# Two of eight gate/up weight chunks made ternary inside the token loop, PE entering the FFN without a barrier, and the FFN's x loaded behind the last fill of round 15

## The edit

```diff
-    SPLIT = [(8, 0)] * 6 + [(4, 4)] * 7 + [(8, 0), (4, 4), (8, 0)]   # (sums, conversions)
+    SPLIT = ([(0, 9)] * 5 + [(4, 5)] * 6 + [(2, 7)] * 3 + [(2, 0)] +  # (conversions, sums)
+             [(8, 0)] * 2)
+    EARLY = 16
 def sp_attn(e):
+        def pieces(t):          # fill p waits until piece p - 4 is summed or clipped
...
         for t in range(NT):     # xres as before, then pieces(t)
...
+            pieces(t)
+        e.wait_ge(rq_evac, NT + 1)
+        for t in range(4):
+            e.dma_start(out=XQ[:, t, :, :]..., in_=xq_scr[t, :, :]).then_inc(xqf_in[t], 16)
+        pieces(NT)
 def pe_attn(e):                 # the sums over the partitions, in round 4 and round 14
-                if t == 5:
+                if t == DOWN_T:
                     e.wait_ge(abs_sum, 1)
                     e.matmul(pb[7][:, 288:289], onesf[:, :], stt[:, 0:1], ...)
+                if t == GU_T:
+                    e.wait_ge(abs_sum, 2)
+                    e.matmul(pb[7][:, 289:291], onesf[:, :], stt[:, 1:3], ...)
-        e.wait_ge(abs_sum, 2)
-        e.matmul(pb[4][:, 0:2], onesf[:, :], stt[:, 1:3], ...).then_inc(abs_tot, 1)
 def dve_attn(e):
+            if t == GU_T:
+                e.wait_ge(abs_done, 96)
+                e.reduce_sum(stt[:, 1:2], absS[:, 32:64], axis=AX.X)
+                e.reduce_sum(stt[:, 2:3], absS[:, 64:96], axis=AX.X).then_inc(abs_sum, 1)
...
             if prev:
-                wd_clips(t - 1, 2, 4)        # was between k_copy and the gate product m1
...
+                if not now:
+                    clips(t, 0, 2)
                 o_copy(0, k)
+                if now:
+                    clips(t, 0, 2)
                 o_copy(1, k)
+            if not now:
+                clips(t, 2, 8)
             if now:
                 pt_copy(t, 2)
-                wd_clips(t, 0, 1)
+                clips(t, 2, 3)
...
                 r_copy(0, t)
+                clips(t, 3, 4)
                 pt_copy(t, 3)
                 r_copy(1, t)
-                wd_clips(t, 1, 2)
+                clips(t, 4, 6)
...
                 rq_copy(pb[7], t + 2, t + 2 if nxt else None, nxt, True)
+                clips(t, 6, 8)
 def act_attn(e):
                 exps(t, 1)
-                piece(t, 0), piece(t, 1)
+                pieces(t, 0, 2)
                 values_copy(t, 0)
...
                 exps(t, 3)
-                piece(t, 2), piece(t, 3), piece(t, 4)
+                pieces(t, 2, 5)
                 values_copy(t, 2)
-                piece(t, 5)
+                pieces(t, 5, 6)
                 values_copy(t, 3)
-                piece(t, 6), piece(t, 7)
+                pieces(t, 6, 9)
+        pieces(NT, 0, 8)
 def pool_attn(e):
-        e.wait_ge(o_out[0], 16 * 8)
-        e.wait_ge(o_out[1], 16 * 8)
 def sp_ffn(e):
+        e.wait_ge(o_out[0], 16 * 8)
+        e.wait_ge(o_out[1], 16 * 8)
         e.dma_start(out=outb[:, :], in_=outb_in[:, :]).then_inc(outb_ready, 16)
-        for t in range(4): (the four loads of XQ)
-        for idx in range(64):
+        for idx in range(EARLY, 64):
 def act_ffn(e):
-        for idx in range(8):
-            round_slab(idx)
         for nt in range(8):
             for t in range(GRP):
-                if nt < 7:
+                silu(t, nt)
+                if nt < 6:
                     for q in range(8 * t // 3, 8 * (t + 1) // 3):
-                        round_slab(8 * nt + 8 + q)
-                silu(t, nt)
+                        round_slab(8 * nt + EARLY + q)
 def dve_ffn(e):                 # the same turn: gated(t, nt), then the clips of chunk nt + 2
 def tensor_program(e):
         stage_end(e, pe_done)
-        stage_start(e, 2)
         pe_ffn(e)
```

More of the change, by code:

```diff
@@ L532, in build_nc @@
     abs_sum = sem("abs_sum")
-    abs_tot = sem("abs_tot")
     wd_scale = sem("wd_scale")
@@ L585, in s_view, with piece_kind @@
             "p (b h j) -> p h b j", b=2, h=4)
-    SPLIT = [(8, 0)] * 6 + [(4, 4)] * 7 + [(8, 0), (4, 4), (8, 0)]
-    ABS0 = [sum(a for a, c in SPLIT[:t]) for t in range(NT + 1)]
-    CNV0 = [sum(c for a, c in SPLIT[:t]) for t in range(NT + 1)]
-    assert ABS0[NT] == 96 and CNV0[NT] == 32
+    SPLIT = ([(0, 9)] * 5 + [(4, 5)] * 6 + [(2, 7)] * 3 + [(2, 0)] +
+             [(8, 0)] * 2)
+    EARLY = 16
+    PIECE0 = [sum(a + c for c, a in SPLIT[:t]) for t in range(NT + 2)]
+    ABS0 = [sum(a for c, a in SPLIT[:t]) for t in range(NT + 2)]
+    CNV0 = [sum(c for c, a in SPLIT[:t]) for t in range(NT + 2)]
+    assert ABS0[NT - 1] == 96 and CNV0[NT + 1] == 32 + EARLY
+    DOWN_T = 4
+    GU_T = 14
+    def piece_kind(t, k):
+        c = SPLIT[t][0]
+        return (False, CNV0[t] + k) if k < c else (True, ABS0[t] + k - c)
     def half_slab(m, sl):
@@ L598, in half_slab, with gu_piece, gu_place @@
         return src[sl // 2, :, 1024 * (sl % 2):1024 * (sl % 2) + 1024]
+    def gu_piece(idx):
+        nt, q = divmod(idx, 8)
+        return half_slab(1 + q // 4, 4 * nt + q % 4)
+    def gu_place(idx):
+        nt, q = divmod(idx, 8)
+        k0 = 2 * (q % 4)
+        return (WG, WU)[q // 4][:, nt, k0:k0 + 2, :]
     def slab_ints(buf):
@@ L605, in sp_attn @@
     def sp_attn(e):
+        def pieces(t):
+            for k in range(sum(SPLIT[t])):
+                p = PIECE0[t] + k
+                if p >= 4:
+                    u = max(u for u in range(NT + 1) if PIECE0[u] <= p - 4)
+                    of_abs, n = piece_kind(u, p - 4 - PIECE0[u])
+                    if of_abs:
+                        e.wait_ge(abs_done, n + 1)
+                    elif n < 32:
+                        e.wait_ge(wd_clip, n + 1)
+                    else:
+                        e.wait_ge(slab_clip, n - 31)
+                of_abs, n = piece_kind(t, k)
+                if of_abs:
+                    src = half_slab(n // 32, n % 32)
+                elif n < 32:
+                    src = half_slab(0, n)
+                else:
+                    src = gu_piece(n - 32)
+                e.dma_start(out=slabA[:, p % 4, :], in_=src
+                            ).then_inc(ab_in[p % 4], 16)
         for t in range(NT):
@@ L611, in sp_attn @@
                         ).then_inc(xr_in[t % 2], 16)
[L612 to L626, removed]
+            pieces(t)
+        e.wait_ge(rq_evac, NT + 1)
+        for t in range(4):
+            e.dma_start(out=XQ[:, t, :, :].rearrange("p a n -> p (a n)"),
+                        in_=xq_scr[t, :, :]).then_inc(xqf_in[t], 16)
+        pieces(NT)
     def pe_attn(e):
@@ L886, in pe_attn @@
                     vgate_chunk(pb[7], t + 2)
-                if t == 5:
+                if t == DOWN_T:
                     e.wait_ge(abs_sum, 1)
                     e.matmul(pb[7][:, 288:289], onesf[:, :], stt[:, 0:1],
+                             start=True, stop=True)
+                if t == GU_T:
+                    e.wait_ge(abs_sum, 2)
+                    e.matmul(pb[7][:, 289:291], onesf[:, :], stt[:, 1:3],
                              start=True, stop=True)
@@ L895, in pe_attn @@
                 inst.then_inc(rq_mm, 1)
-        e.wait_ge(abs_sum, 2)
-        e.matmul(pb[4][:, 0:2], onesf[:, :], stt[:, 1:3],
-                 start=True, stop=True).then_inc(abs_tot, 1)
     def dve_attn(e):
@@ L938, in rq_copy @@
                                        op=Alu.add)
-            if n == 7:
-                e.tensor_scalar(out=wsc[:, 3:4], in0=bank[:, 288:289],
+            w = {DOWN_T + 2: (0, 1), GU_T + 2: (1, 3)}.get(n)
+            if w:
+                e.tensor_scalar(out=wsc[:, 3 + w[0]:3 + w[1]],
+                                in0=bank[:, 288 + w[0]:288 + w[1]],
                                 scalar1=1.0 / (D * INNER), scalar2=1e-5,
@@ L952, in rq_copy @@
             last.then_inc(rq_evac, 1)
-            if n == 7:
+            if w:
                 e.wait_ge(rq_evac, n + 1)
-                e.reciprocal(out=wsc[:, 0:1],
-                             in_=wsc[:, 3:4]).then_inc(wd_scale, 1)
+                e.reciprocal(out=wsc[:, w[0]:w[1]],
+                             in_=wsc[:, 3 + w[0]:3 + w[1]]
+                             ).then_inc(wd_scale, 1)
         def row_max(t, g):
@@ L1040, in r_copy, with clips @@
                             in1=routb[:, sl], op=Alu.add).then_inc(r_evac, 1)
[L1042 to L1053, removed]
+        def clips(t, k0, k1):
+            for k in range(k0, min(k1, SPLIT[t][0])):
+                n = CNV0[t] + k
+                p = PIECE0[t] + k
+                if n < 32:
+                    e.wait_ge(rq_mm, n // 2 + 1)
+                    e.wait_ge(wd_round, n + 1)
+                    dst = WD[:, n, :]
+                    ints = slab_ints(slabA[:, p % 4, :])
+                else:
+                    e.wait_ge(v_mm, 2 * NT + 2)
+                    e.wait_ge(slab_round, n - 31)
+                    dst = gu_place(n - 32)
+                    ints = slab_ints(slabA[:, p % 4, :]).rearrange(
+                        "p (a n) -> p a n", a=2)
```

(82 more changed lines are left out.)

## The program it belongs to

```python
def _L0_ffn_ref(x, w_gate, w_up, w_down):
    def _weight_quant(w):
        scale = 1.0 / jnp.clip(jnp.mean(jnp.abs(w)), 1e-05)
        return jnp.clip(jnp.round(w * scale), -1.0, 1.0) / scale
    def _act_quant(x):
        scale = 127.0 / jnp.clip(jnp.max(jnp.abs(x), axis=-1, keepdims=True), 1e-05)
        return jnp.clip(jnp.round(x * scale), -128.0, 127.0) / scale
    def _bitlinear(x, w):
        return jnp.einsum('bsi,oi->bso', _act_quant(x), _weight_quant(w))
    gate = jax.nn.silu(_bitlinear(x, w_gate))      # w_gate, w_up: 4096 x 1024
    up = _bitlinear(x, w_up)
    return _bitlinear(gate * up, w_down)           # w_down: 1024 x 4096

xn = _layernorm(x)                                 # x: 4 x 4096 x 1024, f32
x = x + attention(xn) + _L0_ffn_ref(xn, w_gate, w_up, w_down)
```

## The kernel as it stood

| | us |
|---|---|
| median of 3 runs (1414.09 to 1420.19) | 1419.33 |
| the profiled execution | 1413.53 |
| its span, slowest core | 1412.0 |
| PE busy | 1169.6 (83%) |
| DVE busy | 730.5 (52%) |
| ACT busy | 617.2 (44%) |
| PE idle ahead of its first gate/up matmul | 30.54 |
| one Abs of a piece on ACT (L1209), its busy time | 1.08 |
| one rounding in the loop (L1214) | 1.45 |
| one rounding in the FFN (L1356) | 1.42 |

### Its profile

One profiled execution on the slowest core, in us unless ns is written; L12 is line 12 of the kernel. 1 busy time (PEld: TensorE's weight loads), 2 busy tenths in 40 slices (PEclk: granted clock), 3 DMA queues, 4 the chain that ended last, 5 costly groups with the idle time before them and its releaser, 6 DMA issues.

```text
span 1412.0 us, 24891 instructions; the slowest of 8 cores (1387.8 to 1412.0 us)
## 1 busy us (share of the span) xinstructions
PE 1169.6 (83%) x9088; PEld 651.6 (46%) x9088; DVE 730.5 (52%) x1332; ACT 617.2 (44%) x961; POOL 119.1 (8%) x134
## 2 busy tenths in 40 slices
PE   0524689999998899723887999999999999999987
PEld 0212266767666667411333444444444444444443
DVE  4556567877888788714565333334333343333321
ACT  1648437777777667717785422122221222221300
POOL 1285000000000000000000000000000000000010
PEclk9755699999999999966898999999999999999998
DMA  9997516757666666539893011011110111100010
GB/s 208 212 219 217 167 37 184 241 178 242 190 199 210 191 195 231 176 110 318 264 292 117 0 38 33 6 38 38 38 38 0 38 38 38 38 31 1 31 60 30
DMA packets 54727, 174.13 MB, mean 123 GB/s; under 512 B 6352, under 2 KB 8656, under 8 KB 54608
## 3 DMA queue, kind: packets, MB, share of 16 engines
q1 hardware_dynamic: 43488, 145.28, 33.4%
q0 software_dynamic: 11120, 27.27, 8.0%
HBM read 162.03 MB, written 20.97 MB: 130 GB/s over the span
## 4 chain that ended last, share of the span: by engine, by line
PE 66%; DVE 11%; DMA 9%; ACT 6%; issue 6%; SPq 1%; DVEq 0%; ACTq 0%; POOLq 0%; POOL 0%; PEldq 0%; PEld 0%
PE psum L1505 14%; PE psum L1507 14%; PE psum L1518 8%; PE psum L1520 8%; DMA xb<-x_own 5%; PE psum L633 5%; PE psum L641 4%; PE psum L845 4%; ACT slab L1356 3%; DMA slab<-wg_l 2%; PE psum L1493 2%; PE psum L688 1%; DVE smax L960 1%; DMA xb<-x_other 1%; PE psum L706 1%
## 5 line engine op out<-in xcount | busy, mean ns | idle before, releaser
L1505 PE MATMUL psum<-WG,XQ 128*128 128x512 fp8e4 x1024 | 396.5, 387 | 56.4 <-DVE WU L1400 54.1
L1507 PE MATMUL psum<-WU,XQ 128*128 128x512 fp8e4 x1024 | 396.0, 387 | 0.0
L1366 ACT ACTIVATE sg_sb<-psum,gsc 128x512 f32<-128x512 f32 x128 | 87.3, 683 | 452.3 <-PE psum L1505 452.3
L1518 PE MATMUL psum<-WD,xh 128*128 128x512 fp8e4 x512 | 197.1, 385 | 6.4 <-DVE yb L1453 6.4
L1520 PE MATMUL psum<-WD,xh 128*128 128x512 fp8e4 x512 | 197.1, 385 | 0.0
L1423 DVE SCALAR_TENSOR_TENSOR H<-psum,usc,sg_sb 128x512 f32<-128x512 f32 x128 | 95.9, 749 | 193.8 <-ACT sg_sb L1366 193.8
L1505 PEld LDWEIGHTS psum<-WG,XQ 128*128 128x128 bf16 x1024 | 101.9, 100 | 182.3 <-issue 69.6
L1507 PEld LDWEIGHTS psum<-WU,XQ 128*128 128x128 bf16 x1024 | 101.7, 99 | 121.6 <-issue 8.7
L1412 DVE TENSOR_SCALAR xh<-psum 128x1024 bf16<-128x1024 f16 x64 | 41.3, 687 | 218.2 <-PE psum L1493 218.2
L633 PE MATMUL psum<-XN,Wqkv 128*128 128x128 bf16 x2112 | 132.2, 222 | 24.1 <-DVE lsf L1105 22.0
L633 PEld LDWEIGHTS psum<-XN,Wqkv 128*128 128x128 bf16 x2112 | 123.4, 99 | 27.8 <-issue 27.4
(11 more groups left out here) (161 smaller groups left out, 1384.8 us busy)
## 6 DMA issues: line engine op xcount, KB each, us to landing
slabA<-wd_l SPq DMA_DIRECT2D x64, 512.0 KB, 7.1
slabA<-wg_l SPq DMA_DIRECT2D x32, 512.0 KB, 7.8
slabA<-wu_l SPq DMA_DIRECT2D x32, 512.0 KB, 7.4
slab<-wg_l SPq DMA_DIRECT2D x32, 512.0 KB, 6.6
slab<-wu_l SPq DMA_DIRECT2D x32, 512.0 KB, 6.3
xb<-x_own SPq DMA_DIRECT2D x16, 512.0 KB, 24.2
xb<-x_other SPq DMA_DIRECT2D x16, 512.0 KB, 8.7
xres<-x_own SPq DMA_DIRECT2D x16, 512.0 KB, 9.4
```

Source lines behind the costliest of these rows:

```text
L1505: gi = e.matmul(bg[:, :], XQ[:, t % 4, kk, :], WG[:, nt, kk, :], start=(kk == 0), stop=(kk == 7))
L1507: ui = e.matmul(bu[:, :], XQ[:, t % 4, kk, :], WU[:, nt, kk, :], start=(kk == 0), stop=(kk == 7))
L1518: e.matmul(pd[:, 0:512], xh[:, k % 2, kc, :], WD[:, kc, 0:512], start=(kc == 0), stop=(kc == 31))
```

## Forecast, written ahead of the run

First FFN chunks were taken as bound by the weight stream, the token loop by waits for fills. FFN -22, rounds 5 to 13 +9, other rounds +5, gate product -2: -10 us, so 1409 us; range 1388 to 1436 us.

## Timing with the edit

Change in run time: +2.2%.

| | us |
|---|---|
| before, median of 4 runs (1414.09 to 1420.19) | 1418.44 |
| after, median of 4 runs (1441.15 to 1460.11) | 1444.3 |
| ratio after / before | 1.0222, 95% interval 1.0159 to 1.0284 |
| profiled execution: span before, span after | 1412.0, 1439.2 |

The change makes the kernel 2.2% slower (1.6% to 2.8% by the interval), outside the forecast range of 1388 to 1436 us and on the other side of the time before. In some executions of any of these kernels the cores of one die or of both run at a lower granted clock and take longer; ratios leave these out, while medians and ranges, here and in the experiments, are over all executions.

What follows compares the result with a forecast made beforehand.

Steps and rivals of the forecast that it cites:

- The chain that it named for the token loop: Rounds 5 to 13: first clip, fifth piece's landing and sum, then the ninth's in the same buffer: 18.4 us plus two landings.
- the landing time: Fills of the fifth and ninth piece, rounds 5 to 13: 4.4 us each, near the fastest 3.8, as they go nearly alone.
- The forecast's own rival: Token loop: landings of 5.5 us or more, 3 us more for nine rounds, ending at about 1428 us; no separate chance given.
- Rounds 0 to 4 and 14: Token loop: the ninth piece in rounds 0 to 4 and round 14's wait for all sums add some 5 us.
- The 2 us that the forecast gave back: Token loop: no clips stand ahead of the gate product any more, which gives back perhaps 2 us.
- The FFN's start: First FFN chunks: two fewer save 29.8 us, less 3.4 for the matmul tail and about 4 for later start: about 22.
- bound by the weight stream and not by PE: First FFN chunks: the weight stream sets the pace, 14.9 us for each chunk of eight pieces.
- the loop's term: Rounds 5 to 13: a round goes from 26.3 to 27.2 us, about 1 us more in nine rounds, 9 us.

## Afterwards

### Why the prediction was wrong

The forecast was 1409 us, faster by 10 us; the kernel took 1444.3 us, slower by 26 us. The chain that it named for the token loop was there, with its landings taken too short; a second hold-up behind it, the clock, and most of the cost in the other rounds were missing.

**The main cause.** The token loop grew by 64 us, and 45.5 us of it in rounds 5 to 13, where a round went from 26.1 to 31.1 us. The new order puts a round's conversions first. Their buffers come free when DVE clips them, the first 15.9 us into the round in the mean; the fifth piece's fill, let go by this, lands 5.4 us later in the mean, and the ninth's, let go by the fifth's sum, takes 6.5 us more; and ACT sums these pieces before it begins the next round's softmax, for which DVE and PE wait. Two runs show it. With a fifth buffer, and ACT taking a round's last two pieces after the next round's second group of exponentials, the same work in the same nine rounds took 237.1 us instead of 280.0, and the kernel 1382.65 us, 0.9767 of the time before. With only the order put back, sums first and the clips where they had stood, they took 251.4 us and the kernel 1417.62 us.

**The step that failed: the landing time.** The forecast wrote a round as 18.4 us (the first clip 15 us into the round, the clip, two sums) and two landings, and took 4.4 us for a landing, "as these fills go out nearly alone". In the chain of the nine rounds the fifth piece's fill took 5.4 us in the mean and the ninth's 6.5, together 11.9 us instead of 8.8. That is 3.1 of the 3.9 us by which a round of 31.1 us missed the 27.2 us of the forecast; the rest, 0.8 us, is in the 18.4 us, which came out at 19.2. The fills were not alone. The queue's timeline of the changed kernel (start, length, what) has, in round 13, the fifth to ninth fill let go within 5.2 us and the residual's load right behind; at 601.11 us GpSimd sends the 512 KB of `obuf` out as well:

```profile
599.44 5.17 SPq L646 DMA_DIRECT2D slabA<-wu_l  x5
604.71 0.61 SPq L652 DMA_DIRECT2D xres<-x_own  x1
```

The first of these five landed in 3.5 us and the last in 8.3. That company is what lengthens a landing is argued from such rows and was not tried by itself. The forecast's own rival, landings of 5.5 us or more, was the likelier case: the trace of before had a median of 7.4 us, and the 3.8 us near which the forecast stayed was the best of 128 fills. The rival's sum of 1428 us was still 16 us short. The Trainium skill, "DMA: Bandwidth & Descriptors", section "Anatomy of one DMA — SWDGE (gpsimd) path", gives about 2 us fixed plus the bytes at 436 GB/s for a transfer of that path, an estimate of 3.2 us for 512 KB. The shortest landing here, on the other path, was 3.5 us, near that; half of the fills in the nine rounds took 6.4 us or more.

**Only one of the hold-ups was seen.** The forecast followed the fifth piece's buffer and not the fourth conversion's. With the first two clips done 7 us earlier in the round, the kernel took 1437.83 us and the nine rounds 270.0 us, since the fourth clip and one landing then ended rounds 5 to 10. With a fifth buffer alone it was the same clip in rounds 5 to 9; the nine rounds took 268.0 us and the kernel 1420.24 us. Rounds 11 to 13 have no fourth conversion: there the last piece's fill, leaving last of four, took 9.9 to 10.2 us.

**Rounds 0 to 4 and 14.** The forecast put 5 us on the ninth piece in rounds 0 to 4 and on round 14's wait for all sums. Rounds 1 to 4 alone grew by 13.0 us, rounds 14 and 15 by 5.8. The ninth piece's fill waits for the fifth sum and took 9.59 us to land in round 1. With five buffers rounds 3 and 4 were as before, 24.7 us each, and rounds 1 and 2 took 27.2; with the last two pieces taken later as well, the four took 99.2 us, as before the change. The 2 us that the forecast gave back for the clips taken from ahead of the gate product were not measured by themselves.

**A cost that the forecast left out: the clock.** In rounds 5 to 13 of the kernel before, PE waited at the turn of a round for at most 1.7 us, and the granted clock was 1.00, 2.4 GHz. In the changed kernel it waited for up to 5.7 us (PE's timeline; in brackets the idle time ahead):

```profile
461.32 2.96 PE L669 MATMUL psum<-XN,Wqkv 128*128 128x128 bf16 x32 [3.10 <-DVE lsf L1158]
494.04 3.57 PE L669 MATMUL psum<-XN,Wqkv 128*128 128x128 bf16 x32 [5.70 <-DVE lsf L1158]
```

The 32 matmuls of 128 columns behind the gap of 5.70 us took 3.57 us at a granted clock of 0.50, which is 1.2 GHz; behind a gap of 1.7 us in the kernel before they took 1.95 us at 1.00. The mean granted clock of the nine rounds was 0.94, and PE's busy time in them grew by 13.9 us, about 1.5 us in a round. It bears on the chain: in two of the nine rounds these matmuls took 1.95 us, behind waits of 3.06 and 1.19 us, and the first clip began 14.3 and 14.5 us into the round; in the other seven, behind waits of 3.10 to 5.70 us, they took 2.54 to 3.57 us, and it began 15.9 to 17.2 us in. So the clock is part of the 5.1 us, and it came back with the gaps closed (216.7 us busy, clock 0.99). The Trainium skill, "TensorE: Matmul & The Clock Gate", section "What's actually happening", says that the gate passes all or half of the pulses by how busy the engine has been lately; by that rule, the traces agree.

**The FFN's start was forecast too small.** The forecast took 29.8 us for two chunks, less 3.4 for the longer tail and 4 for the later start, 22 in all. Measured: -45.1 us from the first FFN load on, and +7.6 us in round 16 ahead of it, 37.5 in all. The first eight pieces were clipped 19.7 us after the first load, before it was 24.9; the last clips of chunks then followed each other every 12.9 us (718.57 to 783.01 us in five steps), before every 15.2 (651.53 to 758.25 in seven). These two stretches, first before, then changed, in the table of windows:

```profile
651.53:758.25 106.72, 83.25 (x336) 34.66 (x336) 64.57 (x96) 85.78 (x78) 0.00 (x0) 0.90 0.82 265
718.57:783.01 64.44, 53.00 (x239) 22.59 (x239) 46.75 (x70) 60.93 (x56) 0.00 (x0) 1.00 0.90 309
```

The forecast had called these chunks bound by the weight stream and not by PE. That was so only in part: in the kernel before ACT waited for PE for 20.8 of the 106.7 us, ahead of its activations of a chunk's products. In the changed kernel, with chunks two ahead, it waited for PE not at all and for fills 3.4 us, and was busy for 60.9 of 64.4 us, so ACT's own work is now near the pace. That the order of work is what removed the wait was not tried by itself. PE's entry without a barrier has no part in it: with the barrier put back, the stretch from the first load to the first rounding of H took 102.1 us (102.9 without) and the kernel 1447.99 us.

**What of the number was luck.** With the two landings as measured, a round would have come to 30.3 us, the loop's term to 9 x (30.3 - 26.3) = 36 us instead of 9, and the sum to 1419 - 22 + 36 + 5 - 2 = 1436 us; with the round as measured, 31.1 us, it would have been 43 and 1443 us. That this is near the 1444.3 us measured is chance: the FFN's start gave 15.5 us more than forecast, and the rounds outside 5 to 13 cost 18.8 us instead of 5, two misses that cancel.

### What to carry to other kernels

Ask of every buffer in a ring what frees it, how late in the round that is, and which work stands behind the piece that will refill it in the same engine's order. A piece with slack of its own should be consumed behind the next round's critical work, not ahead of it: here that and one more buffer turned a loss of 2.2% into a gain of 2.3% with the same work. The same is said of a single transfer: "Issue the DMA early, do compute, wait on its semaphore late" (the Trainium skill, "DMA: Bandwidth & Descriptors", "Rules for kernel authors"); the runs here add that in a ring "early" is decided by the engine that frees the buffer. And take the median landing of the very stretch for a fill that is waited for; the minimum is no forecast for one that leaves behind others (3.5 us for the first of five here, 8.3 us for the last).

### What was not expected of the hardware

Half of the fills of 512 KB took 6.4 us or more in rounds 5 to 13 though the DMA engines were busy for only 0.55 of that time. In the same rounds of the other kernels the median was 7.4 us at a busy share of 0.65 (before the change), 5.9 at 0.64 (sums first), 7.8 at 0.57 (five buffers) and 8.0 at 0.71 (the last two pieces taken later). So the landing time of these fills does not follow the mean load alone: the two kernels with five buffers, in which more fills can be under way at once, have the longest. That what leaves with a fill decides is read from the traces and was not tried by itself.
